# Two heads' new-key probabilities transposed together, x split ahead of the last page loads, and a rolled loop over head pairs written out, in a paged-attention layer on one core

## The chip, the cores and the metric

The kernel runs on one core of a Trainium2 chip. The metric is the device time of one execution in microseconds (us). The engines are TensorE (PE in the rows, with its weight loads as PEld), VectorE (DVE), ScalarE (ACT), GpSimd (POOL) and SyncE (SP, which here only issues transfers). ScalarE issues some transfers too; what its sequencer does is named ACTq, that of SyncE SPq, that of VectorE DVEq.

## What is computed

Two layers, each added to its input. The first is attention with new and cached keys, 64 sequences of 32 tokens of width 512, 32 query heads and 8 key heads of width 128; the second is a small gathered two-layer network over the result (the last 55 us or so of the time).

```python
q = rmsnorm(x @ Wq.T) * q_norm_w ; k = rmsnorm(x @ Wk.T) * k_norm_w ; v = x @ Wv.T
q, k = rope(q, pos), rope(k, pos)                 # pos = cache_seqlens + 0..31
kc, vc = k_cache[block_table], v_cache[block_table]   # 16 pages of 32 keys: 512 cached keys
k_all, v_all = concat([kc, k], 1), concat([vc, v], 1) # and the 32 new ones: 544 keys
scores = (q . k_all) / sqrt(128), cached keys at or past cache_seqlens masked
o = softmax(scores) . v_all ; x = x + o @ Wo.T
x = x + masked(gelu(x @ W_sess[session] + b) @ W2 + b2)
```

## The kernel before

**Tiles.** Four head pairs `p` (a pair is two key heads with their eight query heads) run over sixteen tiles `t` of four sequences (128 tokens). `T = 16 p + t` numbers the 64 tiles. A tile has eight steps `u`: sequence `b = u // 2`, key head `hk = u % 2`. In a step, 128 rows (four query heads of 32 tokens) meet 544 keys.

**A step, engine by engine.** Each engine has its own program, and they meet at semaphores. With `u` the current step:

- TensorE: waits `v_max` of step u-1, computes the scores of u into the single PSUM area `pS` (six matmuls, `scores`), transposes the probabilities of u-1 (`pt`: four 128-column blocks into `pPT`, and the 32 new keys' probabilities into `pPN`), does a share of the next tile's projections (`pF<-WH,XH` and so on) or of the last tile's output projection (`pF<-WOH,OTH`), some transposes of queries (`pQ`), and multiplies the probabilities of u-2 with the values (`pv`: `pO<-PTS,VV` and, for the new keys, `pO<-PN,VN`). Numbers in full precision are split in a high and a low part, three matmuls a product.
- VectorE: `masked` (adds the mask to the scores, scales, writes `PB`, finds the row's extreme), `otl` (low part of the output of u-3), `pn` (copies the new keys' transposed probabilities of u-1 out of `pPN`), at odd u `mask` (the mask of the next sequence), `norm` (reciprocal and scaling of `PB`), and behind these a share of the next tile's work: `squares`, `normalise`, `qtl`, and at u = 7 `xl`, the low part of x for the tile after the next.
- ScalarE: `oth`, `exp` (exponential of `PB` with its row sum), `pt` (copies `pPT` to `PTS`), at u = 3 to 7 two to four page loads of the next tile (`load_k`, L355, after a register load of their addresses, L351), and evacuations; at u = 7, behind the loads, `xh`, the high part of x.
- GpSimd: gathers of V, the rotary embedding, reciprocal roots, `new_keys` (the new keys of a sequence into slot 16 of `KK`).
- SyncE: the other page loads, each a transfer of 64 KB, and x, weights, tables and the accumulator, in a fixed order.

**Buffers that the change touches.** `PB` has two halves, one for even and one for odd u, each with 512 cached keys and then 32 new ones. `MASK` has two halves, by the parity of the sequence. `KK` has 17 slots of 32 keys for each sequence: 16 pages and the new keys.

**The order of tiles.** `pairs` writes tiles 0 and 1 out, then one hardware loop over p (L209) whose body is an inner hardware loop (L201, six turns of two tiles), tiles 14 and 15, and tiles 0 and 1 of the next pair. The last pair has its own copy of the inner loop. So the outer loop's branch back is taken behind tiles T = 17 and T = 33 and not behind T = 49. In tiles 14 and 15 the next pair's projection weights are split, in tiles 0 and 1 the heads of `WO` (loaded into `STAGE` or `KIN`, split by `woh` on ScalarE and `wol` on VectorE or GpSimd; the load of heads 6 and 7 is `load_wo(p, 6)`, L396).

Of the kernel before, what the change touches and what calls it, by code (L numbers as in the profile page):

```python
# [17 lines left out]
P = 128  # L18
# [9 lines left out]
SLOTS_K = NPP + 1  # L28
CHUNK = 8
# [34 lines left out]
def cond_resid_kernel(nc, x, xT, wqkv, wo, norm_w, kT, vc, pages, table, lens, lens_b, sess_c, sess_b, chan, seq,  # L64
                      w_sess, b_sess, w2, b2, cst, out):
    ctx = ExitStack()
    with ctx:
# [11 lines left out]
        KK = sb("KK", [P, BT, SLOTS_K, 2, 2, S], F32R)  # L79
# [5 lines left out]
        PB = sb("PB", [P, 2, KEYS])  # L85
        PB4 = PB[:, :, 0:L].rearrange("p i (n k) -> p i k n", k=BLK)
# [13 lines left out]
        MASK = sb("MASK", [P, 2, KEYS])  # L100
# [16 lines left out]
        ANG = PB[:, :, :].rearrange("p i k -> p (i k)")[:, 0:NT * HALF]  # L117
        TURNS = PN[:, :, :].rearrange("p u k -> p (u k)")
        SIN = MASK[:, :, :].rearrange("p i k -> p (i k)")[:, 0:NT * HALF]
# [14 lines left out]
        Y = PB[:, :, :].rearrange("p i k -> p (i k)")[:, 0:1024].rearrange("p (i n) -> p i n", i=2)  # L134
# [62 lines left out]
        def pairs(e, tile, after):  # L197
# [11 lines left out]
            with e.Fori(0, NP - 1) as p:  # L209
# [10 lines left out]
        def done(T, u):  # L220

            return T * UN + (u + 1)

# [123 lines left out]
        def load_k(e, p, t, b, lo, hi):  # L347
# [29 lines left out]
        def _(sp):  # L377
# [98 lines left out]
            def tile(p, T, t, par, ahead, nxt, c):  # L476
# [136 lines left out]
        def _(pool):  # L613
# [14 lines left out]
            def new_keys(T, b, start=False):  # L628
# [9 lines left out]
                nc.gpsimd.tensor_copy(KK[:, b, NPP, :, :, :],  # L638
# [105 lines left out]
        def _(act):  # L744
# [14 lines left out]
            def exp(T, u):  # L759

                act.wait_ge(v_max, done(T, u))
                nc.scalar.activation(PB[:, u % 2, :], PB[:, u % 2, :], ACT.Exp, bias=BIAS[:, u:u + 1], scale=-1.0,  # L762
# [168 lines left out]
        def _(dve):  # L931
# [12 lines left out]
            def mask(T, t, b):  # L944

                nc.vector.tensor_scalar(MASK[:, b % 2, 0:L], RAMP[:, :], LENB[:, bass.ds(t * BT + b, 1)], 0.0,
# [558 lines left out]
```

## Time and profile before

| | before |
|---|---|
| median of 3 runs | 2445.37 us (2440.89 to 2445.59) |
| the profiled execution | 2443.5 us |
| its span, first to last instruction | 2441.5 us |
| TensorE busy | 2312.0 us (95%) |
| VectorE busy | 1826.6 us (75%) |
| ScalarE, GpSimd busy | 1138.7 us (47%), 1125.3 us (46%) |

The table shows one engine nearly always busy. Busy shares are averages over the span, so the rows below also cut it into stretches, and the chain of waits says what released each instruction.

### The profile page before, as it was taken

The page shows a single profiled execution, that of the slowest core. Times are in us where ns is not written, and L with a number is a line of the kernel's source. Part 1 is how long each engine was busy: PE and PEld are TensorE (multiplying, and loading weights), DVE is VectorE, ACT ScalarE, POOL GpSimd, SP SyncE. Part 2 cuts the span into 40 slices and gives each one's busy share as a digit, 9 for nine tenths or more (in the row PEclk, how much of TensorE's full clock was granted, in tenths as well). Part 3 has the DMA queues.
Part 4 walks back from the last instruction along what each step waited for, and adds up shares of the span by engine and source line. Part 5 has one row for each costly group of instructions (what it writes and reads, how often), then busy time and mean ns, then how long its engine had stood idle before and what let it go on. Part 6 is the DMA issues. An engine that isn't in the chain of part 4 may idle for free.

```text
span 2441.5 us, 60483 instructions
## 1 busy us (share of the span) xinstructions
PE 2312.0 (95%) x15361; PEld 2071.1 (85%) x15361; DVE 1826.6 (75%) x5844; ACT 1138.7 (47%) x2725; POOL 1125.3 (46%) x1344
## 2 busy tenths in 40 slices
PE   2599999999999999999999999999999999999996
PEld 2488999999888999999898999999888999999982
DVE  7577777777776777777777777777778777777766
ACT  3254444444544444444554444444455444444445
POOL 6254444454453454445445445444545444544450
PEclk7799999999999999999999999999999999999999
DMA  8877777777877777777877777777787677677753
GB/s 253 272 236 226 216 218 221 220 215 229 253 232 207 221 215 218 226 218 220 243 233 219 228 221 218 218 223 213 230 250 233 204 217 210 205 207 215 208 161 129
DMA packets 723453, 537.32 MB, mean 220 GB/s; under 512 B 78752, under 2 KB 638128, under 8 KB 723248
## 3 DMA queue, kind: packets, MB, share of 16 engines
q1 hardware_dynamic: 538224, 330.11, 46.1%
q0 software_dynamic: 37408, 134.78, 18.3%
q10 hardware_dynamic: 147680, 70.84, 10.2%
q8 instruction: 53, 0.87, 0.1%
q14 instruction: 88, 0.72, 0.1%
HBM read 492.43 MB, written 47.19 MB: 221 GB/s over the span
## 4 chain that ended last, share of the span: by engine, by line
PE 74%; DVE 8%; SPq 5%; issue 5%; ACTq 3%; ACT 2%; DMA 2%; POOL 0%; DVEq 0%; POOLq 0%
PE pF L1247 30%; PE pO L1339 15%; PE pS L1247 13%; PE pPT L1320 8%; PE pO L1340 4%; SPq L355 4%; ACTq L355 2%; PE pQ L1292 2%; PE pPN L1321 2%; DVE PB L959 1%; ACTq L351 1%; DVE XL L942 1%; ACT XH L746 1%; DMA STAGE<-in_wo 1%; SPq L351 1%
## 5 line engine op out<-in xcount | busy, mean ns | idle before, releaser
L762 ACT ACTIVATE PB<-PB,BIAS 128x544 f32<-128x544 f32 x512 | 384.5, 751 | 704.0 <-DVE BIAS L959 704.0
L959 DVE CUSTOM_DVE_ANT_0 PB<-pS,MASK 128x544 f32<-128x544 f32 x512 | 369.8, 722 | 310.2 <-PE pS L1247 292.7
L1339 PEld LDWEIGHTS pO<-PTS,VV 128*128 128x128 f32 x4096 | 525.9, 191 | 65.0 <-DVE OTL L942 30.6
L1339 PE MATMUL pO<-PTS,VV 128*128 128x128 f32 x4096 | 543.9, 276 | 24.0 <-DVE OTL L942 22.9
L624 POOL DMA_INDIRECT VV<-in_vc,IDXC x256 | 271.5, 1060 | 603.7 <-PE pO L1340 461.8
L1247 PE MATMUL pS<-KK,QTH 128*128 128x288 f32 (+1 forms) x2048 | 456.6, 312 | 9.7 <-POOL KK L638 3.7
L645 POOL TENSOR_TENSOR RSTD<-RV,EXPO 128x4 f32<-128x4 f32 (+1 forms) x192 | 184.9, 963 | 486.7 <-DVE RV L997 482.7
L1247 PE MATMUL pF<-WH,XH 128*128 128x512 f32 x768 | 317.4, 413 | 56.2 <-DVE WL L942 29.6
L1320 PE MATMUL pPT<-IDENT,PB 128*128 128x128 f32 x2048 | 334.7, 286 | 3.6 <-DVE PB L974 3.6
L1247 PEld LDWEIGHTS pS<-KK,QTH 128*128 128x128 f32 x2048 | 322.1, 191 | 14.2 <-issue 9.8
L1247 PE MATMUL pF<-WH,XL 128*128 128x512 f32 x768 | 315.0, 410 | 0.0
L1247 PE MATMUL pF<-WL,XH 128*128 128x512 f32 x768 | 310.2, 404 | 0.0
L1247 PE MATMUL pS<-KK,QTL 128*128 128x288 f32 (+1 forms) x1024 | 298.4, 291 | 0.0
L746 ACT ACTIVATE PTS<-pPT 128x512 f32<-128x512 f32 x512 | 295.8, 578 | 0.3 <-PE pPN L1321 0.3
L974 DVE TENSOR_SCALAR PB<-PB,RS 128x544 f32<-128x544 f32 x512 | 279.7, 546 | 18.0
L1320 PEld LDWEIGHTS pPT<-IDENT,PB 128*128 128x128 f32 x2048 | 288.4, 209 | 5.3 <-DVE PB L974 3.4
L657 POOL TENSOR_TENSOR QU<-QU,TAB 128x512 f32<-128x512 f32 (+1 forms) x192 | 254.1, 1323 | 82.9 <-DVE QU L1003 73.2
L1247 PEld LDWEIGHTS pF<-WH,XH 128*128 128x128 f32 x768 | 146.6, 191 | 93.0 <-DVE XL L942 34.3
L746 ACT ACTIVATE OTH<-pO 128x128 fp32r<-128x128 f32 x512 | 139.8, 273 | 172.9 <-PE pO L1340 158.6
L1247 PE MATMUL pF<-WOH,OTH 128*128 128x512 f32 x512 | 213.6, 417 | 0.7 <-DVE OTL L942 0.7
L1247 PE MATMUL pF<-WOL,OTH 128*128 128x512 f32 x512 | 207.5, 405 | 0.0
L1247 PE MATMUL pF<-WOH,OTL 128*128 128x512 f32 x512 | 202.7, 396 | 0.0
(110 smaller groups left out, 3881.1 us busy)
## 6 DMA issues: line engine op xcount, KB each, us to landing
KK<-kd SPq DMA_DIRECT2D x3088, 64.0 KB
KK<-kd ACTq DMA_DIRECT2D x1008, 64.0 KB
ACC<-accd SPq DMA_DIRECT2D x64, 256.0 KB
accd<-ACC SPq DMA_DIRECT2D x64, 256.0 KB
XR<-in_xT SPq DMA_DIRECT2D x63, 256.0 KB
TAB<-tabd SPq DMA_DIRECT2D x63, 256.0 KB
kd<-KOUT SPq DMA_DIRECT2D x26, 512.0 KB
STAGE<-in_wqkv SPq DMA_DIRECT2D x13, 512.0 KB
```

The costliest lines, as they stand in the source:

```text
L355: e.dma_start(KK[:, b, lo + i, :, :, :].rearrange("p h l k -> p (h l k)").bitcast(U8), kd_bytes[bass.ds(at, PAGE_BYTES)].rearrange("(d n) ...
L624: nc.gpsimd.indirect_dma_start(out=VV[:, b, :, :].rearrange("p k c -> p (k c)"), out_offset=None, in_=vc, in_offset=bass.IndirectOffsetOnA ...
L645: nc.gpsimd.tensor_tensor(RSTD[:, h0:h0 + n], RV[:, h0:h0 + n], EXPO[:, 0:n], ALU.pow).then_inc(g_rstd, 1)
L657: nc.gpsimd.tensor_tensor(u, by_head(QN[:, cols], n), c, ALU.mult).then_inc(g_u, 1)
L746: return nc.scalar.activation(dst, src, ACT.Copy, **kw)
L762: nc.scalar.activation(PB[:, u % 2, :], PB[:, u % 2, :], ACT.Exp, bias=BIAS[:, u:u + 1], scale=-1.0, accum_out=RSUM[:, u:u + 1]).then_inc( ...
L959: nc.vector.tensor_tensor_reduce(out=PB[:, u % 2, :], in0=pSC, in1=MASK[:, u // 2 % 2, :], scale=-SCALE, scalar=3e38, op0=ALU.add, op1=ALU ...
L974: nc.vector.tensor_scalar(PB[:, u % 2, :], PB[:, u % 2, :], RS[:, u:u + 1], None, ALU.mult).then_inc(v_norm, 1)
L1247: last = mm(dst, a, b, start=(i == 0), stop=(i == total - 1))
L1320: turn(pPT[:, k * P:(k + 1) * P], PB4[:, u % 2, k, :], IDENT[:, :])
L1339: mm(pO[:, 0:P], VV[:, b, k, hk * D:(hk + 1) * D], PTS[:, u % 2, k, :], start=(k == 0), stop=False)
L1340: mm(pO[:, 0:P], VN[:, par, hk * D:(hk + 1) * D], PN[:, u, :], start=False, stop=True).then_inc(t_pv, 1)
```

## The change

Four things are changed.

1. **New keys side by side.** `PB` is one row of 1088 columns. The odd head's probabilities lie in columns 0 to 543 as 512 cached keys and then the new ones; the even head's in 544 to 1087 with the new ones first. So the new keys of both heads are 64 neighbouring columns, and at odd u one transpose of 64 columns does both. For this `KK` gets an 18th slot: pages in slots 1 to 16, the new keys of head 0 in slot 0 and of head 1 in slot 17 (still one copy on GpSimd). `MASK` becomes zeros, mask, zeros in one buffer, read from column 0 or 32. VectorE copies both heads' new keys behind the odd head's transpose, that is in the next even step.
2. **Waits that follow.** At even u `masked` also waits for `t_pt` of step u-1, since the transpose of u-1 still reads the even half of `PB`. `mask` stands behind `norm`, since there is one mask. The wait for `v_pn` moves from `pt` to `pv` of the same step for even u.
3. **x split earlier.** At u = 7 `xh` stands ahead of ScalarE's last page loads. On SyncE, in tile 1 of a pair, the load of `WO` heads 6 and 7 stands ahead of the next tile's first page loads.
4. **Pairs written out.** The outer loop over p is a Python loop; the inner ones stay hardware loops. In the head of the kernel the sine goes back into the buffer of its angles and waits for the second angle step.

```diff
-            with e.Fori(0, NP - 1) as p:
+            for p in range(NP - 1):
...
+        def probs(u):
+            return PB[:, KEYS:2 * KEYS] if u % 2 == 0 else PB[:, 0:KEYS]
+
+        def cached(u, k):
+
+            base = KEYS + S if u % 2 == 0 else 0
+            return PB[:, base:base + L].rearrange("p (n k) -> p k n", k=BLK)[:, k, :]
...
+                if known(t) == 1:
+                    wo_split(sp, p, 4, s_step)
+                    sp.sem_inc(s_step, 1)
+                    load_wo(p, 6)
                 p1, t1 = (p, t + 1) if ahead else (p + 1, 0)
                 if ahead or nxt:
                     keys(p1, T + 1, t1, 0, 0, NPP // 2)
...
-                    if known(t) == 1:
-                        wo_split(sp, p, 4, s_step)
-                        sp.sem_inc(s_step, 1)
-                        load_wo(p, 6)
                     keys(p1, T + 1, t1, 0, NPP // 2, NPP)
...
-            act.wait_ge(v_angle, 1)
+            act.wait_ge(v_angle, 2)
             nc.scalar.activation(SIN, ANG, ACT.Sin).then_inc(a_sin, 1)
-            act.wait_ge(v_angle, 2)
...
                         pt(T, u - 1)
+                    if u == 7 and (ahead >= 2 or nxt):
+                        xh(T + 2)
                     if u >= 3 and (ahead or nxt):
...
-                        if u == 7 and (ahead >= 2 or nxt):
-                            xh(T + 2)
...
                 dve.wait_ge(t_s, done(T, u))
+                if u % 2 == 0 and not (known(T) == 0 and u == 0):
+
+
+                    dve.wait_ge(t_pt, done(T, u - 1))
                 dve.wait_ge(v_mask, T * BT + (u // 2 + 1))
...
-                nc.vector.tensor_copy(PN[b * S:(b + 1) * S, u, :], pPN[0:S, 0:P]).then_inc(v_pn, 1)
+                for hk in range(2):
+                    nc.vector.tensor_copy(PN[b * S:(b + 1) * S, u - 1 + hk, :],
+                                          pPN[(1 - hk) * S:(2 - hk) * S, 0:P]).then_inc(v_pn, 1)
...
-                    if not (first and u < 1):
+                    if u % 2 == 0 and not (first and u < 1):
                         pn(T, u - 1)
+                    norm(T, u)
                     if u % 2:
                         if ahead or u < UN - 1:
                             mask(T, t, u // 2 + 1)
                         elif nxt:
                             mask(T + 1, 0, 0)
-                    norm(T, u)
...
                     pe.wait_ge(a_pt, done(T, u - 1))
-                    pe.wait_ge(v_pn, done(T, u - 1))
+                    if u % 2:
+                        pe.wait_ge(v_pn, done(T, u - 2))
                 for k in range(BLK):
-                    turn(pPT[:, k * P:(k + 1) * P], PB4[:, u % 2, k, :], IDENT[:, :])
-                turn(pPN[0:S, 0:P], PB[:, u % 2, L:KEYS], IDENT[:, :]).then_inc(t_pt, 1)
+                    last = turn(pPT[:, k * P:(k + 1) * P], cached(u, k), IDENT[:, :])
+                if u % 2:
+
+
+                    last = turn(pPN[0:2 * S, 0:P], PB[:, L:L + 2 * S], IDENT[:, :])
+                last.then_inc(t_pt, 1)
...
                     mm(pO[:, 0:P], VV[:, b, k, hk * D:(hk + 1) * D], PTS[:, u % 2, k, :], start=(k == 0), stop=False)
+                if not wait_p:
+
+                    pe.wait_ge(v_pn, turned)
```

How the instructions stand on two engines, before and after:

VectorE, steps 7 and then 0 of the tiles inside the inner loop, before (line, operation, out<-in, what it waits for; ISA is the masking instruction and its read of the extreme):

```order
L959 ISA PB,BIAS<-pS,MASK 128x544 [waits t_s,v_mask]
L959 ISA BIAS 128x1
L942 TENSOR_TENSOR OTL<-pO,OTH 128x4x32 [waits a_oth]
L985 COPY PN<-pPN 32x128 [waits t_pt]
L946 ISA
L946 TENSOR_SCALAR MASK<-RAMP,LENB 128x512
L972 RECIPROCAL RS<-RSUM 128x1 [waits a_exp]
L974 TENSOR_SCALAR PB<-PB,RS 128x544 [waits v_rs]
L1021 REGISTER_ALU
L942 TENSOR_TENSOR XL<-XR,XH 128x512 [waits a_xh]
```

The same in the changed kernel, up to the masking of step 0:

```order
L974 ISA PB,BIAS<-pS,MASK 128x544 [waits t_s,v_mask]
L974 ISA BIAS 128x1
L953 TENSOR_TENSOR OTL<-pO,OTH 128x4x32 [waits a_oth]
L988 RECIPROCAL RS<-RSUM 128x1 [waits a_exp]
L990 TENSOR_SCALAR PB<-PB,RS 128x544 [waits v_rs]
L957 ISA
L957 TENSOR_SCALAR MASK<-RAMP,LENB 128x512
L1040 REGISTER_ALU
L953 TENSOR_TENSOR XL<-XR,XH 128x512 [waits a_xh]
L966 ISA
L971 REGISTER_ALU [waits t_pt,t_s]
L974 ISA PB,BIAS<-pS,MASK 128x544 [waits v_mask]
```

The copy of the new keys is gone from the odd step, the mask has moved behind the scaling of `PB`, and step 0's masking waits for `t_pt` as well as `t_s`.

ScalarE at the end of tile 1 of the first pair, before, where the outer loop begins (L209):

```order
L762 ACTIVATE PB,RSUM<-PB,BIAS 128x544 [waits v_max]
L746 ACTIVATE PTS<-pPT 128x512 [waits t_pt]
L351 TENSOR_LOAD PLACE
L355 DMA KK<-kd 128x512 x3
L746 ACTIVATE XH<-XR 128x512 [waits t_qkv,d_xr]
L209 UNCONDITIONAL_BRANCH
L201 UNCONDITIONAL_BRANCH
L201 ISA
```

And in the changed kernel:

```order
L774 ACTIVATE PB,RSUM<-PB,BIAS 128x544 [waits v_max]
L758 ACTIVATE PTS<-pPT 128x512 [waits t_pt]
L758 ACTIVATE XH<-XR 128x512 [waits t_qkv,d_xr]
L362 TENSOR_LOAD PLACE
L366 DMA KK<-kd 128x512 x3
L204 UNCONDITIONAL_BRANCH
L204 ISA
```

The split of x now stands ahead of the address load and the three page loads, and the outer loop is gone.

SyncE in tile 1 of a pair, before, from the store of keys on:

```order
L372 DMA kd<-KOUT 128x8x128 [waits v_kl,d_x0]
L351 TENSOR_LOAD PLACE [waits t_s]
L355 DMA KK<-kd 128x512 x8
L396 DMA STAGE<-in_wo 128x1024 [waits v_wol,g_wol]
L351 TENSOR_LOAD PLACE [waits t_s]
```

And in the changed kernel:

```order
L383 DMA kd<-KOUT 128x8x128 [waits v_kl,d_x0]
L407 DMA STAGE<-in_wo 128x1024 [waits v_wol,g_wol]
L362 TENSOR_LOAD PLACE [waits t_s]
L366 DMA KK<-kd 128x512 x8
L362 TENSOR_LOAD PLACE [waits t_s]
```

The load of `WO` heads 6 and 7 has passed one address load and eight page loads.

## Rows read from the trace of the kernel before

**Rows 1.** The page: each engine's busy us, share of the span, instructions.

```profile
PE 2312.0 (95%) x15361; PEld 2071.1 (85%) x15361; DVE 1826.6 (75%) x5844; ACT 1138.7 (47%) x2725; POOL 1125.3 (46%) x1344
```

**Rows 2.** The chain that ended last: start, us (the piece's own), engine and line.

```profile
1008.16 0.22 PE pQ L1292 x2
...
1027.97 0.49 PE pPT L1320 x4
1028.46 0.11 PE pPN L1321
...
1032.30 0.49 PE pPT L1320 x4
```

**Rows 3.** Instruction groups by shape: busy us, mean ns of one, idle before.

```profile
L1321 PEld LDWEIGHTS pPN<-IDENT,PB 128*32 128x32 f32 x512 | 55.6, 109 | 0.0
L1292 PEld LDWEIGHTS pQ<-IDENT,QU 128*128 128x128 f32 x640 | 80.5, 143 | 36.3 <-issue 15.2 <-POOL QU L663 3.3
```

**Rows 4.** Timeline, step 0 of a tile in the inner loop: start, us [idle before].

```profile
1052.73 0.52 PE L1247 MATMUL pS<-KK,QTH 128*128 128x288 f32 x2
1053.49 0.63 ACT L746 ACTIVATE XH<-XR 128x512 fp32r<-128x512 f32 x1 [1.14 <-issue]
1054.06 0.27 PE L1321 MATMUL pPN<-IDENT,PB 128*32 128x128 f32 x1
1054.15 0.84 DVE L942 TENSOR_TENSOR XL<-XR,XH 128x512 fp32r<-128x512 f32 x1 [0.94 <-ACT XH L746]
1054.92 0.71 DVE L959 CUSTOM_DVE_ANT_0 PB<-pS,MASK 128x544 f32<-128x544 f32 x1
1058.04 0.51 PE L1247 MATMUL pS<-KK,QTH 128*128 128x288 f32 x2
```

**Rows 5.** Timeline, step 0 of tile 14 of the first pair.

```profile
580.18 0.52 PE L1247 MATMUL pS<-KK,QTH 128*128 128x288 f32 x2
581.99 0.72 DVE L959 CUSTOM_DVE_ANT_0 PB<-pS,MASK 128x544 f32<-128x544 f32 x1
585.11 0.51 PE L1247 MATMUL pS<-KK,QTH 128*128 128x288 f32 x2
```

**Rows 6.** Timeline of VectorE: step 2, step 3, and a step 7.

```profile
1028.26 0.72 DVE L959 CUSTOM_DVE_ANT_0 PB<-pS,MASK 128x544 f32<-128x544 f32 x1 [2.05 <-PE pS L1247]
1029.90 0.16 DVE L972 RECIPROCAL RS<-RSUM 128x1 f32<-128x1 f32 x1 [0.52 <-ACT PB L762]
...
1033.79 0.49 DVE L946 TENSOR_SCALAR MASK<-RAMP,LENB 128x512 f32<-128x512 f32 x1
...
1051.55 1.05 DVE L946 TENSOR_SCALAR MASK<-RAMP,LENB 128x512 f32<-128x512 f32 x1
```

**Rows 7.** Who waited for whom over the span: us, times, longest.

```profile
DVE PB L959 <- PE pS L1247: 292.7, 280, 2.8
```

**Rows 8.** Stretches: tiles 17+18, 33+34, 49+50, one inner tile; length, engines, clock, DMA.

```profile
690.00:770.10 80.10, 73.12 (x480) 65.43 (x478) 57.92 (x179) 36.90 (x89) 38.30 (x45) 0.98 0.75 220
1268.00:1346.90 78.90, 72.86 (x478) 65.56 (x478) 57.73 (x179) 36.83 (x89) 38.32 (x45) 0.98 0.75 220
1847.20:1921.90 74.70, 71.62 (x479) 63.96 (x478) 58.12 (x179) 36.27 (x88) 38.29 (x44) 1.00 0.77 230
1052.70:1088.10 35.40, 35.12 (x240) 32.04 (x239) 26.70 (x88) 16.33 (x40) 16.11 (x21) 1.00 0.77 222
```

**Rows 9.** The chain at the end of tile 17.

```profile
712.42 5.78 DMA STAGE<-in_wo
...
731.56 4.67 issue
```

**Rows 10.** Timeline of the same place: page loads, weight split, TensorE behind the branch.

```profile
708.28 3.75 SPq L355 DMA_DIRECT2D KK<-kd  x8
718.22 1.15 ACT L746 ACTIVATE WOH<-STAGE 128x512 fp32r<-128x512 f32 x2 [2.08 <-DMA STAGE<-in_wo]
731.95 0.53 PE L1247 MATMUL pS<-KK,QTH 128*128 128x288 f32 x2 [3.29 <-issue]
```

More of the change, by code:

```diff
@@ L28 @@
 SLOTS_K = NPP + 1
+PLACES_K = NPP + 2
 CHUNK = 8
@@ L78, in cond_resid_kernel @@
         XH, XL = sb("XH", [P, CH, P], F32R), sb("XL", [P, CH, P], F32R)
-        KK = sb("KK", [P, BT, SLOTS_K, 2, 2, S], F32R)
+        KK = sb("KK", [P, BT, PLACES_K, 2, 2, S], F32R)
         VV = sb("VV", [P, BT, BLK, VC])
@@ L84, in cond_resid_kernel @@
         PLACE = sb("PLACE", [B, NP * NPP], I32)
-        PB = sb("PB", [P, 2, KEYS])
-        PB4 = PB[:, :, 0:L].rearrange("p i (n k) -> p i k n", k=BLK)
+        PB = sb("PB", [P, 2 * KEYS])
         PTS = sb("PTS", [P, 2, BLK, P])
@@ L99, in cond_resid_kernel @@
         QN, U, V = QU[:, 0:QC + KC], QU[:, QC + KC:2 * (QC + KC)], QU[:, 2 * (QC + KC):]
-        MASK = sb("MASK", [P, 2, KEYS])
+        MASK = sb("MASK", [P, S + KEYS])
         ACC = sb("ACC", [P, HID])
@@ L115, in cond_resid_kernel @@
         IDXW = sb("IDXW", [P, NT], U32)
-        ANG = PB[:, :, :].rearrange("p i k -> p (i k)")[:, 0:NT * HALF]
+        ANG = PB[:, 0:NT * HALF]
         TURNS = PN[:, :, :].rearrange("p u k -> p (u k)")
-        SIN = MASK[:, :, :].rearrange("p i k -> p (i k)")[:, 0:NT * HALF]
+        SIN = ANG
         TABS = VV[:, 2:4, :, :].rearrange("p b (t h) c -> p b t (h c)", h=2).rearrange("p b t (c d) -> p b t c d", d=D)
@@ L133, in cond_resid_kernel @@
         Z = VF[:, 3072:4096].rearrange("p (i n) -> p i n", i=2)
-        Y = PB[:, :, :].rearrange("p i k -> p (i k)")[:, 0:1024].rearrange("p (i n) -> p i n", i=2)
+        Y = PB[:, 0:1024].rearrange("p (i n) -> p i n", i=2)
         HB = [a.rearrange("p (h n) -> p h n", h=2)
@@ L637, in new_keys @@
                 pool.sem_inc(g_step, 1)
-                nc.gpsimd.tensor_copy(KK[:, b, NPP, :, :, :],
+                ends = KK[:, b, :, :, :, :].rearrange("p n h l s -> p (n h) (l s)")[:, 0:2 * PLACES_K:2 * PLACES_K - 1, :]
+                nc.gpsimd.tensor_copy(ends.rearrange("p h (l s) -> p h l s", l=2),
                                       KN[:, :, :, b * S:(b + 1) * S].rearrange("p l h s -> p h l s")).then_inc(g_new, 1)
@@ L944, in mask @@
             def mask(T, t, b):
-                nc.vector.tensor_scalar(MASK[:, b % 2, 0:L], RAMP[:, :], LENB[:, bass.ds(t * BT + b, 1)], 0.0,
+                nc.vector.tensor_scalar(MASK[:, S:S + L], RAMP[:, :], LENB[:, bass.ds(t * BT + b, 1)], 0.0,
                                         ALU.add, ALU.min).then_inc(v_mask, 1)
@@ L955, in masked @@
                 dve.wait_ge(t_s, done(T, u))
+                if u % 2 == 0 and not (known(T) == 0 and u == 0):
+                    dve.wait_ge(t_pt, done(T, u - 1))
                 dve.wait_ge(v_mask, T * BT + (u // 2 + 1))
                 dve.sem_inc(v_step, 1)
-                nc.vector.tensor_tensor_reduce(out=PB[:, u % 2, :], in0=pSC, in1=MASK[:, u // 2 % 2, :], scale=-SCALE, scalar=3e38, op0=ALU.add, op1=ALU.min,
+                nc.vector.tensor_tensor_reduce(out=probs(u), in0=pSC,
+                                               in1=MASK[:, (0 if u % 2 == 0 else S):][:, 0:KEYS], scale=-SCALE, scalar=3e38, op0=ALU.add, op1=ALU.min,
                                                accum_out=BIAS[:, u:u + 1]).then_inc(v_max, 1)
@@ L973, in norm @@
                 dve.wait_ge(v_rs, done(T, u))
-                nc.vector.tensor_scalar(PB[:, u % 2, :], PB[:, u % 2, :], RS[:, u:u + 1], None, ALU.mult).then_inc(v_norm, 1)
+                nc.vector.tensor_scalar(probs(u), probs(u), RS[:, u:u + 1], None, ALU.mult).then_inc(v_norm, 1)
             def kl(c):
@@ L1114, in _ @@
             link(nc.vector.memset(PN[:, :, :], 0.0))
-            link(nc.vector.memset(MASK[:, :, L:KEYS], 0.0))
+            link(nc.vector.memset(MASK[:, 0:S], 0.0))
+            link(nc.vector.memset(MASK[:, S + L:S + KEYS], 0.0))
             mask(0, 0, 0)
@@ L1306, in scores @@
                 for lo, hi in ((0, EDGE), (EDGE, SLOTS_K)):
-                    kh, kl = (KK[:, b, lo:hi, hk, i, :] for i in range(2))
+                    kh, kl = (KK[:, b, lo + hk:hi + hk, hk, i, :] for i in range(2))
                     dst = pSC[:, lo * S:hi * S].rearrange("p (n s) -> p n s", s=S)
@@ L1317, in pt @@
                     pe.wait_ge(a_pt, done(T, u - 1))
-                    pe.wait_ge(v_pn, done(T, u - 1))
+                    if u % 2:
+                        pe.wait_ge(v_pn, done(T, u - 2))
                 for k in range(BLK):
-                    turn(pPT[:, k * P:(k + 1) * P], PB4[:, u % 2, k, :], IDENT[:, :])
-                turn(pPN[0:S, 0:P], PB[:, u % 2, L:KEYS], IDENT[:, :]).then_inc(t_pt, 1)
+                    last = turn(pPT[:, k * P:(k + 1) * P], cached(u, k), IDENT[:, :])
+                if u % 2:
+                    last = turn(pPN[0:2 * S, 0:P], PB[:, L:L + 2 * S], IDENT[:, :])
+                last.then_inc(t_pt, 1)
             def pv(T, u, par, wait_bank=True, wait_p=False):
+                turned = done(T, u)
                 if wait_p:
```

4 lines of the change are left out of this document (2 added, 2 removed).

## The prediction, as it was put on record before the changed kernel had run

> **What bounds the kernel now.** The first view is the page: TensorE is busy 2312.0 us of a span of 2441.5, VectorE 1826.6, the others under half [rows 1]. The second is the stretches: an ordinary tile inside the inner loop takes 35.40 us, of which TensorE is busy 35.12 [rows 8]. So over most of the span only work taken off TensorE, or a wait of TensorE's, can move the end. The third is the chain that ended last: in an ordinary tile its pieces are TensorE's alone, without gaps, and it shows what each instruction group really occupies, which the means of overlapping instructions do not [rows 2]. The fourth is the timeline where the chain leaves TensorE: at step 0 of each tile, and at the starts of the head pairs [rows 4, 9, 10]. There are 64 tiles; a step is about 4.3 us.
>
> The span is 2441.5 us, its execution 2443.5, the median of the runs 2445.37. I work in the span and add 2 us, and one more towards the median.
>
> **A. One transpose for two heads.** 512 transposes into `pPN` become 256. In the chain one occupies 0.11 us behind the four of `pPT` [rows 2]. The merged one has 64 columns of weights, which no row shows. The bounds are the 32-column one (weight load 109 ns) and the 128-column transposes of queries (143 ns each; 0.22 us for two in the chain, so 0.11 each) [rows 2, 3]. Both pace at 0.11, so I take 0.11 and save 256 x 0.11 = 28.2 us; were the merged one slower by the whole difference of the weight loads, 0.034, it would be 19.5. The Trainium skill ("TensorE: Matmul & The Clock Gate", "LDWEIGHTS (loading the stationary operand)") speaks against this term: a weight load takes a time in proportion to its columns, so one load of 64 would take what two of 32 took. If that set the pace, nearly nothing would be saved and the sum below would end 28 us higher; the two rows of the chain, where four times the columns pace alike, contradict it.
>
> **B. Step 0 of each tile.** In the row, step 0 takes 1058.04 - 1052.73 = 5.31 us, and VectorE's masking starts 2.19 after the first scores, because it stands behind `xl`, which waited 0.94 for `xh`, which waited 1.14 while ScalarE issued its page loads [rows 4]. In tile 14 the masking starts 1.81 after the scores and the step takes 4.93 [rows 5]: 0.38 less in both, so the step follows the masking one for one (through `norm`, `qtl`, and the scores of step 1). Now `xh` passes one address load and three page loads, so it no longer makes `xl` wait. `xl` ended at 1054.99; without its 0.94 of waiting and with the mask (0.49, [rows 6]) now between, it ends at about 1054.5. But the masking gets a new wait, for the transpose of step 7, which ends at 1054.33; with the 0.3 that VectorE takes to follow a semaphore (the masking at 1028.26 follows scores that ended at 1027.97, [rows 2, 6]) it starts at 1054.6, 1.9 after the scores. So step 0 becomes about 5.0, and saves 0.3 here. Some tiles stand less late, so I take 0.27 over 54 ordinary tiles: 14.6 us. Bounds: nothing, if `xl` stays late; 0.4 each, 22, if the whole lateness goes. The page loads that `xh` has passed move by its 0.63 us; they serve step 2 of the next tile, a tile's length away.
>
> **C. The outer loop written out.** The branch back is taken behind tiles 17 and 33. The chain has a gap of 4.67 us there that nothing released, on VectorE, and TensorE's first scores behind it come after 3.29 us of idle time that nothing released [rows 9, 10]. The two tiles around the branch take 80.10 and 78.90 us; the same two tiles of the last pair, with no branch behind T = 49, take 74.70 [rows 8]. So the branch costs 5.4 and 4.2, together 9.6 us. The inner loops keep theirs; the stretch of one inner tile ends at such a branch and shows nothing lost [rows 8]. Bounds: 0, if the longer program loses as much elsewhere, and 9.6. The Trainium skill ("Runtime: NRT & Kernel Launch", "Instruction fetch mechanics") says that straight code is fetched ahead and that a taken branch to code outside the buffered window stalls. No run here shows how the longer program is fetched.
>
> **D. Heads 6 and 7 of WO.** SyncE's load went out at 712.42, took 5.78 us to land, and ScalarE stood 2.08 us for it at step 5 [rows 9, 10]. It now passes eight page loads (3.75 us, [rows 10]) and an address load, so it lands before ScalarE asks. The two tiles at the last pair's start take 74.70 against 2 x 35.40 = 70.80, so 3.9 us is all that such a start loses without a branch [rows 8]. Most of it is VectorE's and ScalarE's work for the weights, which stays. I take 1 us for each of four pairs: 4 us, bounds 0 and 12. The passed page loads wait for `t_s` of step 1 and for the weights' splits; they are needed a tile later, which covers it.
>
> **E. What VectorE gets in exchange.** At even steps its masking now starts when the transposes end, 1028.57 and not 1027.97 in the chain: 0.6 us later [rows 2]. At odd steps the mask used to fill the wait for the exponential; now it follows `norm`, and pushes the work behind by about 0.4 (0.49 less what is gained by the copy that moved). The second copy of an even step fits in the 0.52 us for which the reciprocal waits there [rows 6]. Per tile: 4 x 0.6 + 4 x 0.4 = 4.0 us, against 292.7 / 64 = 4.6 us in which VectorE waits for scores [rows 7]. On TensorE's side: scaling of step 2 ends at 1029.90 + 0.7 = 1030.6, its transposes start at 1032.30, so 1.7 us of room, 1.1 after the shift [rows 2, 6]. At step 7 the mask takes 1.05 in front of the reciprocal [rows 6] and no longer does, which gives back 0.3 or more where room is least. So it mostly hides; the idle time, though, is at steps 1 to 3 and the work at 5 to 7. I take 0.05 us a tile, 3 us; bounds 0 and 0.5 a tile, 30. The new wait of `pv` for the copies has TensorE's whole remaining step ahead of it (some 2 us at even steps) and is costed at nothing; if that cover went, the next scores would stand behind it. The later sine of the head falls behind weight splits on VectorE: nothing.
>
> **Sum.** 2441.5 - 28.2 - 14.6 - 9.6 - 4 + 3 = 2388.1 span; plus 2, plus 1: **2391 us**.
>
> **Rivals.**
> - *VectorE eats part of it.* Its idle time lies in other steps than its work; at steps 6 and 7 the shifts of 0.6 and 0.4 outrun TensorE by some tenths, and `pv`'s wait for `otl` or the transposes' for `norm` shows. With 0.5 us a tile, 31 us, and B only half, 7: 2391 + 28 + 7 = 2426. For it: 4.0 against 4.6 is a narrow margin. Against: TensorE's room of over 1 us at most steps.
> - *VectorE becomes the bound, slower.* The place is the masking at even steps behind `t_pt`: if two of its four shifts a tile, 1.2 us, stood on the path, 62 x 1.2 = 74 us against the 56 gained: 2391 - 3 + 74 = 2462. It decides from 0.9 us a tile. Against: only where VectorE has no idle time can they stand on it, and there it comes late anyway and finds the transposes done.
> - *More than forecast.* The pair starts lose their stalls entirely (12 us in D, and tiles 14 and 15), and B gives 22: 2391 - 8 - 7 - 3 = 2373 or below.
> - *Nothing.* The merged transpose costs two (28 us back) and B gives nothing and the long program repays C: 2391 + 28 + 15 + 10 = 2444.
>
> **How the numbers follow.** Forecast (2375 to 2410) 0.66; part eaten (2410 to 2438) 0.19; more (below 2375) 0.06; nothing 0.04; slower 0.05. The range of 8 in 10 takes in the forecast and most of the eaten case and of the higher gain: 2370 to 2420. A measurement of this kernel tells about 0.2%, 5 us, from no change. Faster by more 0.91, within 0.04, slower 0.05.
>
> **What would show it.** A: 256 rows of `pPN` with 64 columns, 0.11 each in the chain. B: step 0 at 5.0 us, the masking behind `pPN` and not behind `xl`. C: no idle of 3 us or more behind tiles 17 and 33, the clock level there through, and the pairs of tiles all near the last one's length. D: ScalarE's split of heads 6 and 7 without a wait for its transfer. E: VectorE's wait for scores becomes one for `pPN` at even steps; ordinary tiles of 34.7 us. Wrong if ordinary tiles stay above 35.2, if idle time of TensorE for `norm` or `otl` appears at steps 6 and 7 of every tile, or if gaps without a releaser appear in the written-out tiles.

## The result and the profile after

The changed kernel takes 2408.95 us (median of 4 runs, 2407.82 to 2413.01) against 2445.48 for the kernel before in the same job: a ratio of 0.9854, 95% interval 0.9834 to 0.9875. The forecast was 2391 within 2370 to 2420, so the direction is right and the time inside the range, but 18 us of the gain are missing. The profiled execution took 2408.34, its span 2406.5, which is 35.0 less than before; 53.4 were forecast.

The page of after, the line that answers to [rows 1], and the new transpose's group, whose columns are those of [rows 3]:

```profile
PE 2286.5 (95%) x15105; PEld 2045.3 (85%) x15105; DVE 1809.6 (75%) x5845; ACT 1128.2 (47%) x2725; POOL 1130.8 (47%) x1344
...
L1345 PEld LDWEIGHTS pPN<-IDENT,PB 128*64 128x64 f32 x256 | 31.5, 123 | 0.0
```

TensorE has 256 instructions fewer (15361 before) and is busy 25.5 us less. The weight load of 64 columns takes 123 ns, between the 109 of 32 columns and the 143 of 128 in [rows 3].

The chain of after in an ordinary tile (start, the piece's us), which answers to [rows 2]; the pieces behind step 0's scores and those behind step 1's:

```profile
1000.79 0.77 PE pS L1267 x6
1001.56 0.48 PE pPT L1341 x4
1002.04 0.11 PE pPN L1345
...
1006.62 0.49 PE pPT L1341 x4
1007.10 0.92 PE pF L1267 x4
```

The 64-column transpose occupies 0.11 us, exactly what the 32-column one did. At the next step nothing stands between `pPT` and `pF`: that 0.11 is gone.

The stretches that answer to [rows 8] (tiles 17+18, 33+34, 49+50, one inner tile; the same columns):

```profile
683.80:755.50 71.70, 70.05 (x471) 63.47 (x469) 57.42 (x180) 36.69 (x90) 38.34 (x46) 1.00 0.82 244
1248.90:1321.00 72.10, 70.13 (x471) 63.49 (x470) 57.44 (x180) 36.57 (x90) 38.26 (x46) 1.00 0.82 239
1816.60:1888.70 72.10, 70.04 (x470) 63.48 (x469) 56.66 (x179) 36.17 (x90) 38.67 (x46) 1.00 0.81 240
996.00:1031.00 35.00, 34.94 (x237) 31.73 (x236) 26.66 (x89) 16.73 (x42) 15.95 (x20) 1.00 0.76 218
```

The pairs of tiles at a head pair's start are now alike, with no gap and a clock of 1.00, and they lost 8.4, 6.8 and 2.6 us: a little more than the forecast gave them. The ordinary tile, of which twelve stand in a row in each head pair, lost only 0.4 us where 0.7 were forecast. So most of the missing time is in the ordinary tiles.

The timeline of after from step 7 to step 1 of such a tile (start, us, what, idle time before in brackets):

```profile
996.54 0.51 PE L1267 MATMUL pS<-KK,QTH 128*128 128x288 f32 x2
998.42 0.71 DVE L974 CUSTOM_DVE_ANT_0 PB<-pS,MASK 128x544 f32<-128x544 f32 x1
999.06 0.29 DVE L953 TENSOR_TENSOR OTL<-pO,OTH 128x128 fp32r<-128x128 f32 x1
999.40 0.97 PEld L1365 LDWEIGHTS pO<-PTS,VV 128*128 128x128 f32 x8 [0.41 <-DVE OTL L953]
1000.41 0.62 ACT L758 ACTIVATE XH<-XR 128x512 fp32r<-128x512 f32 x1
1000.54 0.52 PE L1267 MATMUL pS<-KK,QTH 128*128 128x288 f32 x2
1001.15 0.68 DVE L953 TENSOR_TENSOR XL<-XR,XH 128x512 fp32r<-128x512 f32 x1
1001.88 0.27 PE L1345 MATMUL pPN<-IDENT,PB 128*64 128x128 f32 x1
1002.52 0.72 DVE L974 CUSTOM_DVE_ANT_0 PB<-pS,MASK 128x544 f32<-128x544 f32 x1 [0.69 <-PE pPN L1345]
1005.61 0.51 PE L1267 MATMUL pS<-KK,QTH 128*128 128x288 f32 x2
```

Two things are to be seen. `xl` no longer waits for `xh` and ends 0.69 us before the masking of step 0 can start; what holds that masking is the transpose. And at step 7 TensorE's `pv` stands 0.41 us for `otl`, because the masking in front of it starts 1.88 us after the scores. Step lengths in us, from one step's scores to the next one's, as medians over the 48 inner tiles (tiles 2 to 13 of each pair) of the profiled execution; "tile" is the median of whole tiles:

| step | 0 | 1 | 2 | 3 | 4 | 5 | 6 | 7 | tile |
|---|---|---|---|---|---|---|---|---|---|
| before | 5.29 | 4.32 | 4.33 | 4.33 | 4.34 | 4.58 | 4.32 | 3.88 | 35.4 |
| after | 5.07 | 4.19 | 4.33 | 4.22 | 4.35 | 4.47 | 4.31 | 4.05 | 35.0 |

Steps 1, 3 and 5 (where the transpose of an even head stood) lost 0.11 to 0.13 each. Steps 2, 4 and 6 kept their length: their later masking is hidden. Step 7 should have lost 0.11 too and grew by 0.17; step 0 lost 0.22. The step lengths given below are such medians as well.

### The profile page after: what moved, and what is told of

It reads as the page before. It is cut to its first block, busy times and chain, and to the rows that moved or that the text cites. A ratio compares the mean times of both kernels' runs of the same rounds, so it can differ in the third digit from the quotient of the medians.

```text
span 2406.5 us, 58794 instructions
## 1 busy us (share of the span) xinstructions
PE 2286.5 (95%) x15105; PEld 2045.3 (85%) x15105; DVE 1809.6 (75%) x5845; ACT 1128.2 (47%) x2725; POOL 1130.8 (47%) x1344
## 4 chain that ended last, share of the span: by engine, by line
PE 73%; DVE 13%; issue 5%; ACTq 4%; ACT 3%; SPq 1%; DMA 1%; DVEq 0%
PE pF L1267 28%; PE pO L1365 16%; PE pS L1267 14%; PE pPT L1341 8%; PE pO L1369 4%; DVE PB L974 3%; PE pQ L1312 2%; ACTq L362 2%; ACTq L366 2%; DVE QU L1012 2%; DVE MASK L957 1%; DVE QU L1022 1%; PE pPN L1345 1%; ACT PB L774 1%; SPq L366 1%
## 5 line engine op out<-in xcount | busy, mean ns | idle before, releaser
L1365 PEld LDWEIGHTS pO<-PTS,VV 128*128 128x128 f32 x4096 | 522.0, 192 | 83.7 <-DVE OTL L953 57.2
L1365 PE MATMUL pO<-PTS,VV 128*128 128x128 f32 x4096 | 550.1, 277 | 26.6 <-DVE OTL L953 24.3
L669 POOL TENSOR_TENSOR QU<-QU,TAB 128x512 f32<-128x512 f32 (+1 forms) x192 | 262.9, 1369 | 95.7 <-DVE QU L1022 89.1
L988 DVE RECIPROCAL RS<-RSUM 128x1 f32<-128x1 f32 x512 | 83.9, 164 | 196.4 <-ACT PB L774 176.4
```

The source lines that it names most:

```text
L669: nc.gpsimd.tensor_tensor(u, by_head(QN[:, cols], n), c, ALU.mult).then_inc(g_u, 1)
L988: nc.vector.reciprocal(RS[:, u:u + 1], RSUM[:, u:u + 1]).then_inc(v_rs, 1)
L1365: mm(pO[:, 0:P], VV[:, b, k, hk * D:(hk + 1) * D], PTS[:, u % 2, k, :], start=(k == 0), stop=False)
```

## The experiments

My theory after this: the merged transpose costs one, but the masking's wait for it costs VectorE a lateness that comes out at steps 7 and 0, and x alone had won more than step 0 shows. The rivals: the transpose costs two; the wait is harmless and x simply gave less; the longer program loses elsewhere. Below, "ratio" is against the kernel before in the same job, with its 95% interval; the median of before lay between 2444.0 and 2446.2. Differences between kernels of different jobs carry some 2 us from this.

**The outer loop put back, all else as after.**

```diff
-            for p in range(NP - 1):
+            with e.Fori(0, NP - 1) as p:
```

> The changed kernel with the outer loop over head pairs rolled again, nothing else. If the branch back is what cost the time behind tiles 17 and 33: about 10 to 15 us more than the changed kernel (2419 to 2424), with 3 us of idle time without a releaser on TensorE behind both tiles and none behind tile 49. If the two places were late because of the order of x and WO, which this kernel keeps as changed: within 3 us of the changed kernel (2409 to 2412).

Measured 2427.32, ratio 0.9922 (0.9908 to 0.9935): 18 us more than after. Its stretches of tiles 17+18 and 33+34:

```profile
687.70:766.60 78.90, 73.20 (x471) 65.69 (x470) 57.51 (x180) 36.45 (x90) 38.55 (x45) 0.96 0.73 218
1263.10:1342.40 79.30, 72.44 (x470) 64.48 (x470) 58.05 (x180) 36.42 (x90) 38.53 (x45) 0.98 0.75 222
```

Against 71.70 and 72.10 in after, each branch costs 7.2 us, and the granted clock of the two stretches is 0.96 and 0.98 instead of 1.00. Tiles 49 and 50, with no branch behind them, take 72.60 here and 72.10 in after. The expectation of 10 to 15 us was too low. The gap, as one piece of this kernel's chain behind tile 17, and what the instruction queues loaded from 722 to 735 us (queue, transfers, MB, share of 16 engines):

```profile
727.71 5.76 issue
...
q8 instruction: 3, 0.05, 1.5%
q14 instruction: 7, 0.06, 1.3%
```

These are loads of the program itself: ten in these 13 us. From 1020 to 1110 us, where only inner loops run, there is none, and in after the 24 us from 711 on have two. So instructions are being loaded around the time at which the engines stand at the outer branch, and no load goes with the inner loops' branches there.

The rolled loop costs more than its branches. The two profiled spans differ by 22.8 us. Tiles 17, 18, 33 and 34 hold 14.5 of them; the other inner tiles hold 2.6, and the other tiles 0, 1, 14 and 15 hold 5.8. Among the inner tiles the even ones of the first three pairs are the longer ones. Tile 20 is one, its step 7:

```profile
832.49 0.51 PE L1267 MATMUL pS<-KK,QTH 128*128 128x288 f32 x2
...
836.81 0.51 PE L1267 MATMUL pS<-KK,QTH 128*128 128x288 f32 x2
```

It takes 4.32. The median of step 7 over these 18 tiles is 4.31, against 4.12 in after; in the odd tiles both kernels take 4.03 or 4.04. The masking of step 6 starts 2.08 behind the scores there and not 1.96. In the last pair, whose inner loop stands outside the outer one, this kernel's even tiles take 4.03 as well. VectorE runs 1619 register instructions over this whole kernel and 1334 in after, which fits; that these are the cause was not tested. So the longer program loses nothing in the inner tiles and even gains there.

**x split behind the page loads again, all else as after.**

```diff
-                    if u == 7 and (ahead >= 2 or nxt):
-                        xh(T + 2)
                     if u >= 3 and (ahead or nxt):
...
+                        if u == 7 and (ahead >= 2 or nxt):
+                            xh(T + 2)
```

> The changed kernel with the high part of x behind ScalarE's page loads again, nothing else. If step 0 was shortened by the earlier split: step 0 of the inner tiles back from 5.06 to 5.3 us or more, 54 x 0.25 or so, 10 to 16 us more (2419 to 2425). Rival: the masking of step 0 is now held by the wait for the transposes and by a late step 7, and the place of the split no longer matters: 0 to 3 us more.

Measured 2438.27, ratio 0.9968 (0.9956 to 0.998): 29 us more than after, where 10 to 16 were expected. Only step 0 differs by more than 0.02, 5.56 instead of 5.07. Its timeline at step 0:

```profile
1013.03 0.52 PE L1267 MATMUL pS<-KK,QTH 128*128 128x288 f32 x2
1014.04 0.63 ACT L758 ACTIVATE XH<-XR 128x512 fp32r<-128x512 f32 x1 [1.06 <-issue]
1014.71 0.69 DVE L953 TENSOR_TENSOR XL<-XR,XH 128x512 fp32r<-128x512 f32 x1 [1.03 <-ACT XH L758]
1015.54 0.73 DVE L974 CUSTOM_DVE_ANT_0 PB<-pS,MASK 128x544 f32<-128x544 f32 x1
1018.63 0.51 PE L1267 MATMUL pS<-KK,QTH 128*128 128x288 f32 x2
```

The masking stands behind `xl` again, 2.51 us after the scores, and the step takes 5.60. From 2.51 to 2.19 [rows 4] and to 1.98 (after, above) the step goes 5.60, 5.31, 5.07: the one-for-one relation of the prediction holds there.

**WO's heads 6 and 7 loaded late, all else as after.**

```diff
-                if known(t) == 1:
-                    wo_split(sp, p, 4, s_step)
-                    sp.sem_inc(s_step, 1)
-                    load_wo(p, 6)
...
+                    if known(t) == 1:
+                        wo_split(sp, p, 4, s_step)
+                        sp.sem_inc(s_step, 1)
+                        load_wo(p, 6)
                     keys(p1, T + 1, t1, 0, NPP // 2, NPP)
```

> The changed kernel with the load of WO heads 6 and 7 behind the eight page loads again, nothing else. By the term of the prediction: 4 us more, about 1 us at each of four pair starts, and ScalarE's wait of 1 to 2 us for the transfer back. Rival: ScalarE's wait is slack and nothing changes (within 1 us).

Measured 2409.59, ratio 0.9854 (0.9839 to 0.9869): no difference. ScalarE's split at the place of [rows 10], in this kernel:

```profile
708.87 1.15 ACT L758 ACTIVATE WOH<-STAGE 128x512 fp32r<-128x512 f32 x2 [0.93 <-issue]
```

Here ScalarE does not wait for the transfer even with the late load. At other pair starts it does: two waits for a transfer into `STAGE`, 3.1 us together, where after has none. The time does not show them, so in this kernel they hold nothing up. In the kernel before, the transfer did lie on the chain [rows 9]; no run changes the load's place alone in that kernel.

**The merge alone.** The three edits above together leave only the new layout, the one transpose and its waits (and the small edit of the sine).

> The kernel before with the merged transposes, their buffers and waits alone: loop over pairs rolled, x and WO split as late as before. If the terms add up as the two runs that undid one each showed (18 us for the loop, 29 us for x over the changed kernel's 2409): 2456, so 8 to 12 us slower than the kernel before. If the merge saves its 28 us by itself: 2417 to 2425. In its trace step 0 of inner tiles should take 5.56 and step 7 4.1.

Measured 2463.2, ratio 1.0079 (1.0064 to 1.0095): slower than before by 19 us, where 8 to 12 were expected. Its steps 0 and 7 are 5.60 and 4.05, against 5.29 and 3.88. The 18 us of the loop and the 29 us of x, added to after, give 2456; the other 7 us come with both edits undone together. In the even tiles of the first three pairs step 7 takes 4.31, as with the loop put back, and step 0 takes 5.79, against 5.62 with x late alone.

**All but the merge:** the kernel before with the pairs written out and x split early (the load of `WO` and the sine stay as before).

```diff
-            with e.Fori(0, NP - 1) as p:
+            for p in range(NP - 1):
...
+                    if u == 7 and (ahead >= 2 or nxt):
+                        xh(T + 2)
...
-                        if u == 7 and (ahead >= 2 or nxt):
-                            xh(T + 2)
```

> The kernel before with pairs written out and x split ahead of the page loads, without the merged transposes. If the merge's waits eat what it saves: 2400 to 2412, at most as slow as the changed kernel; step 0 4.8 to 4.9 us, step 7 3.88. If the merge saves a net 10 us or more in the presence of the early x: 2418 to 2425.

Measured 2397.38, ratio 0.9811 (0.9798 to 0.9824): 11.6 us faster than after. With its waits the merge costs time. Steps 7 and 0 in this kernel:

```profile
992.08 0.52 PE L1247 MATMUL pS<-KK,QTH 128*128 128x288 f32 x2
993.31 0.72 DVE L959 CUSTOM_DVE_ANT_0 PB<-pS,MASK 128x544 f32<-128x544 f32 x1
995.96 0.52 PE L1247 MATMUL pS<-KK,QTH 128*128 128x288 f32 x2
997.27 0.73 DVE L959 CUSTOM_DVE_ANT_0 PB<-pS,MASK 128x544 f32<-128x544 f32 x1 [0.61 <-PE pS L1247]
1000.72 0.52 PE L1247 MATMUL pS<-KK,QTH 128*128 128x288 f32 x2
```

Step 0 takes 4.76: with x early, its masking waits for the scores alone and starts 1.31 behind them. Step 7's masking starts 1.23 behind its scores, not 1.88, and step 7 takes 3.88.

**The merged transpose done twice, all else as after.**

```diff
-                    last = turn(pPN[0:2 * S, 0:P], PB[:, L:L + 2 * S], IDENT[:, :])
+                    for _ in range(2):
+                        last = turn(pPN[0:2 * S, 0:P], PB[:, L:L + 2 * S], IDENT[:, :])
```

> The changed kernel with the merged transpose of 64 columns done twice in a row (same result, 256 more of them). If one occupies 0.11 us of TensorE in the chain and TensorE is the bound: 28 us more less what step 7 hides, 18 to 30 us (2427 to 2439). If its price goes by the columns of the weights: under half of the price of a 128-column one, 7 to 14 us more. If TensorE is not the bound in the even steps: under 5.

Measured 2428.46, ratio 0.9934 (0.9921 to 0.9948): 19.5 us more than after for 256 more transposes. Its chain has the two as one piece:

```profile
1005.01 0.22 PE pPN L1346 x2
```

So each costs 0.11, and steps 0, 2, 4 and 6 grow by 0.10 to 0.12. All of it would be 28.2; 19.5 reach the end. Steps 3 and 7 are 0.03 and 0.04 shorter here, and TensorE's weight loads wait 54.1 us in all for `otl` instead of 57.2, so some of the time took the place of other waits. The doubled transpose also moves the masking of the even steps back by 0.11, so the 19.5 is not the price of the transpose alone.

**The wait alone**, put into the kernel without the merge. It does nothing there but delay the masking.

```diff
                 dve.wait_ge(t_s, done(T, u))
+                if u % 2 == 0 and not (known(T) == 0 and u == 0):
+                    dve.wait_ge(t_pt, done(T, u - 1))
```

> The kernel before with pairs written out and the early split of x, each head's new keys transposed for itself as before, and the even steps' masking waiting for the transposes of the last step as in the changed kernel: the suspected cost alone. If that wait is what the merged transpose pays: step 0 from 4.76 to 5.05 to 5.2, step 7 from 3.88 to 4.1 to 4.3, 22 to 36 us over the kernel without it (2419 to 2433). If the cost is in the moved mask and the double copies: within 5 us of it (2397 to 2402).

Measured 2426.69, ratio 0.9923 (0.9909 to 0.9937): 29 us more than without it. That is nearly the whole cost of the merge: 29.3 less the 19.5 of the transpose is 9.8, against the 11.6 measured. Steps 7 and 0:

```profile
1005.13 0.52 PE L1249 MATMUL pS<-KK,QTH 128*128 128x288 f32 x2
1007.00 0.71 DVE L961 CUSTOM_DVE_ANT_0 PB<-pS,MASK 128x544 f32<-128x544 f32 x1
1007.99 0.97 PEld L1341 LDWEIGHTS pO<-PTS,VV 128*128 128x128 f32 x8 [0.29 <-DVE OTL L942]
1009.12 0.52 PE L1249 MATMUL pS<-KK,QTH 128*128 128x288 f32 x2
1011.11 0.72 DVE L961 CUSTOM_DVE_ANT_0 PB<-pS,MASK 128x544 f32<-128x544 f32 x1 [0.76 <-issue]
1014.20 0.51 PE L1249 MATMUL pS<-KK,QTH 128*128 128x288 f32 x2
```

Step 7's masking starts 1.87 behind its scores although step 7 has no new wait: step 6's masking is late, and between the two VectorE's only idle time of note (0.39 us) is that for the exponential, which itself follows the late masking. `otl` is late behind it, and `pv` stands. The 0.76 at step 0 is the time in which the masking stood for the new wait; its releaser is not named in this row, in most others it is `pPN`. At step 0 the masking is 1.99 behind, and the step takes 5.08. Over the span (group of waits: who for whom, us, times, longest), without and with the wait, and then in after:

```profile
PEld pO L1339 <- DVE OTL L942: 28.1, 21, 9.1
```

```profile
DVE PB L961 <- PE pPN L1323: 246.7, 187, 2.7
...
PEld pO L1341 <- DVE OTL L942: 46.0, 72, 9.2
```

```profile
DVE PB L974 <- PE pPN L1345: 183.2, 148, 2.2
PEld pO L1365 <- DVE OTL L953: 57.2, 82, 8.1
```

The waits of TensorE's weight loads for `otl` go from 21 to 72 and, in after, 82: about once a tile.

**One wait instead of two.** `t_pt` of step u-1 comes later on TensorE than `t_s` of step u, so it alone is enough.

```diff
-                dve.wait_ge(t_s, done(T, u))
                 if u % 2 == 0 and not (known(T) == 0 and u == 0):
                     dve.wait_ge(t_pt, done(T, u - 1))
+                else:
+                    dve.wait_ge(t_s, done(T, u))
```

> The changed kernel with the masking at even steps waiting for the transposes alone (they stand behind the scores on TensorE), so one register wait less in the inner loops. If the even step's wait makes step 7 late: masking at even steps 0.78 behind the scores in the inner loops as in the written-out tiles, and not 0.95; step 7 and step 0 shorter by up to 0.17 each, 5 to 14 us less (2395 to 2404). Rival: step 7 is held by VectorE's own work at step 6, which starts late anyway: within 2 us.

Measured 2402.91, ratio 0.9836 (0.9822 to 0.9849): 6 us less than after. In the median the masking of the even steps starts 0.88 behind the end of the scores instead of 0.95 to 0.97, and step 0 takes 4.99 instead of 5.07. The dropped wait had been met long before, so what it cost was its handling: 0.07 us on VectorE. The 0.78 of the expectation was not reached. That was the value of the tiles written out with constants, and there the edit gained nothing: in tiles 14 and 15 the masking of steps 0, 2 and 4 starts 1.79 us behind the first scores in after and 1.82 or 1.83 here, against 1.96 to 1.98 and 1.89 or 1.90 in the inner loops. So the 0.07 shows only inside the hardware loops, where the value waited for lies in a register. The wait alone above had two waits at each even step too, so by this run some 6 of its 29 us are the handling of the second one (an estimate).

**`otl` ahead of the masking at step 7,** on top of one wait, to give TensorE's `pv` what it stands for.

```diff
                 for u in range(UN):
+                    if u == 7:
+                        otl(T, u - 3, par)
                     masked(T, u)
-                    if not (first and u < 3):
+                    if u != 7 and not (first and u < 3):
                         otl(T, u - 3, par)
```

> The changed kernel with the single wait at even steps and, at step 7, the low part of the output ahead of the masking, since TensorE stood there for it. If that is the wait that makes step 7 long: step 7 from 4.02 to 3.8 us, 12 us less than with the single wait (2391). If the masking of step 7 is then late for the scaling: step 0 takes over what step 7 gives, within 4 us of 2403.

Measured 2401.12, ratio 0.9819 (0.9806 to 0.9832): within 2 us of one wait alone. Step 7 falls from 3.98 to 3.77, and step 0 rises from 4.99 to 5.17. Its timeline:

```profile
996.55 0.51 PE L1268 MATMUL pS<-KK,QTH 128*128 128x288 f32 x2
998.39 0.28 DVE L953 TENSOR_TENSOR OTL<-pO,OTH 128x128 fp32r<-128x128 f32 x1
...
1000.33 0.52 PE L1268 MATMUL pS<-KK,QTH 128*128 128x288 f32 x2
1002.37 0.72 DVE L973 CUSTOM_DVE_ANT_0 PB<-pS,MASK 128x544 f32<-128x544 f32 x1 [0.39 <-PE pPN L1346]
1005.46 0.51 PE L1268 MATMUL pS<-KK,QTH 128*128 128x288 f32 x2
```

TensorE comes to step 0 earlier and waits there instead. So the lateness is not one of `otl` but of VectorE's whole line from step 6 to step 0.

**The merge only where its wait is hidden.** Two heads share a transpose in sequences 0 and 1, whose even steps afterwards are 2 and 4. The other sequences have one transpose a head, as before, and so steps 6 and 0 mask without the new wait (one wait everywhere).

```diff
+        MERGED = (0, 1)
+
+        def merged(u):
+            return u % UN // 2 in MERGED
...
-                if u % 2 == 0 and not (known(T) == 0 and u == 0):
+                if u % 2 == 0 and merged(u - 1) and not (known(T) == 0 and u == 0):
                     dve.wait_ge(t_pt, done(T, u - 1))
...
-                if u % 2:
+                if not merged(u):
+                    at = L if u % 2 else KEYS
+                    last = turn(pPN[0:S, 0:P], PB[:, at:at + S], IDENT[:, :])
+                elif u % 2:
                     last = turn(pPN[0:2 * S, 0:P], PB[:, L:L + 2 * S], IDENT[:, :])
```

> The changed kernel with one transpose for both heads in sequences 0 and 1 of a tile alone; sequences 2 and 3 have one for each head, so that the masking of steps 6 and 0 has no wait for the transposes; where it waits for them it does not wait for the scores too. If the wait costs only at steps 6 and 0: step 0 4.76, step 7 3.9, steps 1 and 3 4.2, so 0.22 us a tile less than without any merge: 2397 - 14 = 2383, bounds 2380 to 2390. If the wait or the exposed mask costs at any even step: 2397 or more.

Measured 2388.8, ratio 0.9768 (0.9755 to 0.9782): the fastest of all, 20 us below after and 8.6 below the kernel without the merge. Steps 7 and 0 of its timeline:

```profile
988.32 0.51 PE L1274 MATMUL pS<-KK,QTH 128*128 128x288 f32 x2
989.61 0.71 DVE L978 CUSTOM_DVE_ANT_0 PB<-pS,MASK 128x544 f32<-128x544 f32 x1
...
992.20 0.52 PE L1274 MATMUL pS<-KK,QTH 128*128 128x288 f32 x2
...
993.50 0.73 DVE L978 CUSTOM_DVE_ANT_0 PB<-pS,MASK 128x544 f32<-128x544 f32 x1 [0.43 <-PE pS L1274]
```

Both maskings start 1.3 behind the scores, and the steps are 3.88 and 4.76 again, while steps 1 and 3 keep their 4.21 and 4.22. Against the whole merge with one wait (2402.91) it is 14 us faster.

**The same with sequence 2 as well** (`MERGED = (0, 1, 2)`), which brings the wait to step 6.

> The same with sequences 0, 1 and 2 merged, so the masking of step 6 waits too. If step 7 is late because of that wait: step 5 0.11 shorter, step 7 0.1 to 0.2 longer than with two sequences merged: 0 to 6 us more than that one. If step 7 is late for another reason: 7 us less than it.

Measured 2390.55, ratio 0.9781 (0.9766 to 0.9796): not told apart from the one before. Step 5 is 0.11 shorter (4.47) and step 7 0.10 longer (3.98): the wait at step 6 costs what the saved transpose gives.

## Why the prediction was right, and where it was not

The parts, from the medians of the kernels above:

| term | forecast, us | measured, us | from |
|---|---|---|---|
| A, one transpose | -28.2 | -19.5 | done twice, against after |
| B, x early | -14.6 | -29 | x late, against after |
| C, loop written out | -9.6 | -18 | loop put back, against after |
| D, WO earlier | -4 | 0 | WO late, against after |
| E, VectorE in exchange | +3 | +29 | the wait alone |

They add to -37.5, and after stands 36.5 below before. Against the forecast 18 us of gain are missing, and the terms are not cut quite as the prediction cut them, which the points on B and E put right.

- **A** was right in its price: the transpose of 64 columns occupies 0.11 us, not two times that. By the Trainium skill's rule ("TensorE: Matmul & The Clock Gate", "LDWEIGHTS (loading the stationary operand)") of a time in proportion to columns nearly nothing would have been saved; steps 1, 3 and 5 and the kernel with the transpose doubled contradict it here. That the measured 19.5 is also the prediction's bound is an accident: the price was not smaller. Steps 1, 3 and 5 give it back in full, and step 7, where the wait for `otl` sets the length, gives nothing; the doubled transpose, which is no clean measure, puts what is lost so at 8.7 us.
- **B** named the right chain, and took its own limit from the new wait. The masking at step 0 was forecast 1.9 behind the scores and the step at 5.0; they are 1.98 and 5.07, and the step's median lost 0.22 us, near the 0.27 forecast. What it did not see is what x early gives: 0.49 a tile with the wait (5.56 to 5.07) and 0.53 without (5.29 to 4.76), of which the wait takes 0.31 back. In the sum that loss was booked as a smaller B, and never asked of E.
- **C** was too small. I took the third pair's 74.70 [rows 8] as the length without a branch for the first two. But those two tiles were themselves long: they lost 2.6 us without any branch being taken away. The runs show 71.70 and 72.10 for the first two, so each branch costs 7.2 us, and the rest of the 18 lies in the other tiles that run under the rolled loop, which the prediction gave nothing. The rule of the Trainium skill ("Runtime: NRT & Kernel Launch", "Instruction fetch mechanics"), that straight code is fetched ahead and a far taken branch stalls, agrees with the traces: 5.76 us in which nothing is shown to release the engine and during which instructions are loaded with the branch, no such gap in the longer program. The gap itself was 4.67 in [rows 9] and is 5.76 with the loop put back; why it grew was not tested.
- **D** fell. A wait of ScalarE's was counted as time; with the load late again such waits came back (3.1 us) and the time did not change.
- **E is the step whose mechanism was wrong**: "I take 0.05 us a tile, 3 us; bounds 0 and 0.5 a tile, 30." The wait alone costs 29 us, the end of the bound. The comparison was 4.0 us of lateness a tile against 4.6 of idle, and the text itself said that the idle time lies at steps 1 to 3 and the work at 5 to 7. That is what happens: at steps 2 and 4 the lateness is hidden, at 6 it runs through to step 7's `otl` (0.13 to 0.17 us a tile), and at step 0 it holds the scores of step 1 (0.31). Some 19 of the 29 us are the loss at step 0, which the prediction had put into B; cut its way, E is about 10 against 3 and B about 10 against 14.6 (estimates from 0.31 a tile). So the missing 18 us are, roughly, 9 of A, 7 of E, 4 of B and 4 of D, less the 8 by which C gave more. The rival "VectorE eats part of it" had the place at step 7 and, with 31 us, nearly the whole price; the larger share it had at step 0 only as "B only half". Its 2426 lies 17 us from the measured time, the forecast's 2391 lies 18. That the time fell into the forecast's 2375 to 2410, by 1 us, is luck in part: C gave 8 us more than was asked of it.
- The sign of wrongness that the prediction named, idle time of TensorE for `otl` at step 7 of every tile, appeared: 82 waits against the 21 of the kernel without the merge. The new wait of `pv` for the copies, costed at nothing, shows in no wait of TensorE's in after. Ordinary tiles came to 35.0, between the 34.7 forecast and the 35.2 named as wrong.

The mask behind `norm` cost little: with or without it (after against the wait alone) the masking starts 0.22 behind the end of the scores at steps 1, 3 and 5, and 0.92 against 0.88 at step 7. A kernel with the mask back ahead of `norm` and one `MASK` buffer was written, with 10 to 15 us less expected of it if the exposed mask is what makes step 7 late. It has no time: with one buffer, nothing orders the overwriting of `MASK` behind its read by `masked`. So the mask's place was not measured by itself. A second `PB` row for the even heads, which would take the wait away, was not tried either.

## What to carry to other kernels

A merged instruction saves its own time on its engine, but the buffer that both halves share lives longer, and the next writer waits: price that wait step by step against the idle time of the same step, never a tile's sum against a tile's sum. If it is hidden at some steps only, merge only there: half of the merge gave 8.6 us, the whole of it cost 11.6, and 5.5 with one wait instead of two, which half of it had too. And when one edit removes a wait and another puts one in the same place, cost each as if alone; at step 0 a gain of about 0.5 us a tile and a loss of 0.31 stood in one term.

## What the runs showed of the chip

- Behind other transposes, one of full-precision data takes 0.11 us of the chain whether its weights have 32, 64 or 128 columns (weight loads 109, 123 and 143 ns).
- The taken branch of the outer loop costs 7.2 us (with the granted clock of its two tiles at 0.96 and 0.98), and ten loads of instructions stand around it. The written-out program, in which the loop's body stands three times, shows no such gap. The inner tiles under the rolled loop are the slower ones: 4.31 against 4.12 us at step 7 of the even tiles.
- A wait that has long been met is not free: dropping it at the even steps took 0.07 us off each masking and 6 us off the kernel. This holds inside the hardware loops, where its value lies in a register; in the tiles written out, where it is a constant, dropping it gained nothing (1.79 against 1.82 or 1.83 us behind the scores).
